# h moved through memory, two tiles' work on VectorE re-placed, and a seventh group with two matmuls

### Which function is being tuned?

```python
attn_in = tanh(einsum('bsd,da->bsa', hidden, W1) + b1)
scores = einsum('bsa,a->bs', attn_in, v)          # masked by prompt type, softmax
pooled = einsum('bjl,bld->bjd', p, hidden) / cnt
...
h = (pooled - mu) * rsqrt(var + EPS) * ln_gamma + ln_beta
y = silu(h @ dequant(fc1_q, fc1_scales) + fc1_bias)   # 512 -> 2048
z = y @ dequant(fc2_q, fc2_scales) + fc2_bias         # 2048 -> 512
out = x + pooled + 0.5 * z
```

### What was edited?

The normalised h is written to a buffer of its own (e1[0], free after the weights are made), in batches from 2 on in an order in which each 32-column block is contiguous. Four transfers store it to memory and four load it back turned by blocks. The normalisation no longer waits for the residual addition. The transposes of h start one slot earlier, gamma and beta of its second to fourth part too. The conversion y_hi of tile 5 goes from ScalarE to VectorE, tile 9's y_lo is computed ahead of the normalisation, and group 7 becomes a two-matmul group with a rescale behind it.

```diff
@@ -23,10 +23,10 @@
     ND = D // P
     NF = F // P
     UNITS1 = ((0, 2), (2, 3), (3, 4), (4, 6), (6, 8), (8, 10), (10, 12), (12, 16))
-    UNITS2 = ((0, 1), (1, 2), (2, 3), (3, 4), (4, 5), (5, 6), (6, 8), (8, 9), (9, 12), (12, 16))
-    WHOLE = (0, 3, 5, 9, 10, 11)
+    UNITS2 = ((0, 1), (1, 2), (2, 3), (3, 4), (4, 5), (5, 6), (6, 7), (7, 8), (8, 9), (9, 12), (12, 16))
+    WHOLE = (0, 3, 5, 7, 9, 10, 11)
     EARLY = 3
-    SEGMENTS = ((1, 3, 3), (4, 5, 5), (6, 9, 9))
+    SEGMENTS = ((1, 3, 3), (4, 5, 5), (6, 7, 7), (8, 9, 9))
     NZ = NJ * len(WHOLE)
     NROWS = 2 * ND + NF + 2 + ND * NF
     NG = NF // ND
@@ -133,6 +133,7 @@
         z_ratio = sb("z_ratio", [P, EARLY, D])
         z_ratios = [z_ratio[:, j, :] for j in range(EARLY)] + [e1[1][:, j, :] for j in range(len(WHOLE) - EARLY)]
         units_dram = nc.dram_tensor("units_dram", [NF + len(WHOLE), D], F32, kind="Internal").ap()
+        h_dram = nc.dram_tensor("h_dram", [P // Q, P, NJ * P], F32, kind="Internal").ap()
         QC = 2 * Q
         NC = D // QC
         s2_c, m2_c, i2_c = (h_rows[0:QC, 1 + n, 0:NF * NC].rearrange("p (k j) -> p k j", k=NF) for n in range(3))
@@ -201,6 +202,7 @@
         xt_tr = sem("xt_tr")
         cols_in = [sem(f"cols_in{s}") for s in range(ND)]
         turned = sem("turned")
+        h_out = [sem(f"h_out{j}") for j in range(P // Q)]
         h_moved = sem("h_moved")
         h_turned = sem("h_turned")
         xt_hi = sem("xt_hi")
@@ -271,10 +273,12 @@
         PE_TURN = {24: [("TH", 0), ("TH", 1)], 25: [("TH", 2)], 26: [("TH", 3)]}
         ACT_TURN = {24: [("HF", 0)], 25: [("HF", 1)], 26: [("HF", 2)], 27: [("HF", 3)]}
         DVE_TURN = {25: [("SPLITH", 0)], 26: [("SPLITH", 1)], 27: [("SPLITH", 2)], 28: [("SPLITH", 3)]}
-        ACT_MOVED = {24: [("AFFINE", 0)], 25: [("AFFINE", 1)], 26: [("AFFINE", 2)], 27: [("AFFINE", 3)]}
-        DVE_MOVED = {24: [("TURNH", 0), ("TURNH", 1), ("TURNH", 2), ("TURNH", 3)], 25: [("SPLITH", 0)], 26: [("SPLITH", 1)],
+        ACT_MOVED = {24: [("AFFINE", 0), ("AFFINE", 1)], 25: [("AFFINE", 2)], 26: [("AFFINE", 3)]}
+        DVE_MOVED = {23: [("TURNH", 0), ("TURNH", 1)], 24: [("TURNH", 2), ("TURNH", 3)], 25: [("SPLITH", 0)], 26: [("SPLITH", 1)],
                      27: [("SPLITH", 2)], 28: [("SPLITH", 3)]}
         DELAY = 4
+        Y_CAST = 5
+        Y_SOON, SOON_AT = 9, 16
 
         PE_FIRST = [("USUM", 0), ("U", 0), ("DSUM", 0), ("PZ", 0), ("PZ", 1), ("PZ", 2), ("PZ", 3)]
         ACT_FIRST = [("XT", 0), ("XT", 1), ("XT", 2), ("XT", 3), ("XSH", 0), ("TANH", 0), ("XSH", 1), ("TANH", 1),
@@ -286,7 +290,7 @@
 
 
         DVE_LATE = {0: [("L2", 1), ("D1", 4)], 1: [("D2", 2)], 2: [("D2", 3)], 3: [("L2", 2), ("D1", 6)], 4: [("D2", 4)],
-                    5: [("D2", 5)], 6: [("L2", 4)], 7: [("D1", 8)], 8: [("D2", 6)], 10: [("L2", 6)], 11: [("D1", 10)], 12: [("D2", 8)],
+                    5: [("D2", 5)], 6: [("L2", 4)], 7: [("D1", 8)], 8: [("D2", 6)], 9: [("D2", 7)], 10: [("L2", 6)], 11: [("D1", 10)], 12: [("D2", 8)],
                     14: [("L2", 8)], 15: [("D1", 12)], 16: [("D2", 9)], 19: [("D2", 12)], 22: [("L2", 12)]}
         ACT_LATE = {2: [("W2", 2)], 5: [("W2", 4)], 9: [("W2", 6)], 13: [("W2", 8)], 20: [("W2", 12)]}
 
@@ -342,6 +346,12 @@
 
             hi, lo = ((part_hi, part_lo), (coef, u_rows))[s % 2]
             return first_xt(s) if is_first(a) else (xt_rows[s], hi[:], lo[:])
+
+        normal = e1[0][:].rearrange("p j d -> p (j d)").rearrange("p (q j c d) -> p q j c d", q=P // Q, j=NJ, c=ND)
+
+        def normal_rows(J):
+
+            return normal[:, :, J, :, :].rearrange("p q c d -> p c q d")
 
         def w1_views(k0):
 
@@ -434,12 +444,15 @@
             load_ratios(e1[1][:, 0:len(WHOLE) - EARLY, :], EARLY, len(WHOLE))
 
             def move_h(a):
-                rows = scratch[:, 0:NJ * D].rearrange("p (n d) -> p n d", d=P)
+                rows = e1[0][:].rearrange("p j d -> p (j d)").rearrange("p (q e) -> p q e", q=P // Q)
+                columns = h_cols[:].rearrange("p n d -> p (n d)").rearrange("p (i e) -> p i e", i=P // Q)
                 sp.wait_ge(h_ready, a * NJ + NJ)
-                for i in range(P // Q):
-                    for j in range(P // Q):
-                        piece = slice(j * Q, (j + 1) * Q)
-                        sp.dma_start(h_cols[piece, :, i * Q:(i + 1) * Q], rows[i * Q:(i + 1) * Q, :, piece]).then_inc(h_moved, 16)
+                for j in range(P // Q):
+                    sp.dma_start(h_dram[j, :, :], rows[:, j, :]).then_inc(h_out[j], 16)
+                for j in range(P // Q):
+                    sp.wait_ge(h_out[j], (a - 1) * 16)
+                    sp.dma_start(columns[j * Q:(j + 1) * Q, :, :],
+                                 h_dram[j, :, :].rearrange("(i q) e -> q i e", q=Q)).then_inc(h_moved, 16)
 
             def turn(b, p):
 
@@ -683,7 +696,7 @@
                             y_hi_part(b + ahead, k)
                     for ahead, name, n in cond_steps(b, i, ACT_PLAN, ACT_TURN, ACT_MOVED):
                         steps[name](b + ahead, n)
-                    if i % 4 == 0:
+                    if i % 4 == 0 and i // 2 + 1 != Y_CAST:
                         y_hi_part(b, i // 2 + 1)
                     if is_first(b):
                         for name, k0 in ACT_LATE.get(i, []):
@@ -799,8 +812,10 @@
                     self.wait()
 
             def turn_columns(a, s, p, ch):
-                if s == 0 and by_pe(a - 1):
-                    dve.wait_ge(h_tr, a * ND)
+                if s == 0:
+                    dve.wait_ge(res_added, a * NJ)
+                    if by_pe(a - 1):
+                        dve.wait_ge(h_tr, a * ND)
                 dve.wait_ge(cols_in[s], a * 64)
                 v.transpose(xt_rows[s], x_cols[s][:]).then_inc(turned, 1)
 
@@ -915,15 +930,21 @@
 
             def normalise(a, _, p, ch):
                 for J in range(NJ):
-                    dve.wait_ge(res_added, a * NJ + (J + 1))
-                    v.tensor_scalar(pooled[J], pooled[J], mv[:, J, 0:1], rstd[1][:, J:J + 1], ALU.subtract,
+                    if is_first(a):
+                        dve.wait_ge(res_added, J + 1)
+                        o, i = pooled[J], pooled[J]
+                    elif by_pe(a):
+                        o, i = e1[0][:, J, :], pooled[J]
+                    else:
+                        o, i = normal_rows(J), pooled[J].rearrange("p (c q d) -> p c q d", c=ND, q=P // Q)
+                    v.tensor_scalar(o, i, mv[:, J, 0:1], rstd[1][:, J:J + 1], ALU.subtract,
                                     ALU.mult).then_inc(h_ready, 1)
 
             def turn_h(a, c, p, ch):
                 if c == 0:
-                    dve.wait_ge(h_moved, (a - 1) * 256)
-                chunk = h_cols[:].rearrange("p (j c) n -> p j c n", j=NJ)[:, :, c, :]
-                v.transpose(by_block(h_rows[:, c, :]), chunk).then_inc(h_turned, 1)
+                    dve.wait_ge(h_moved, (a - 1) * 64)
+                chunk = h_cols[:].rearrange("p n d -> p (n d)").rearrange("p (i j c d) -> p c j i d", i=P // Q, j=NJ, c=ND)[:, c]
+                v.transpose(h_rows[:, c, :].rearrange("p (j i d) -> p j i d", j=NJ, d=Q), chunk).then_inc(h_turned, 1)
 
             def split_h(a, c, p=None, ch=None):
                 dve.wait_ge(h_affine, a * ND + (c + 1))
@@ -962,6 +983,11 @@
                 dve.wait_ge(yhi_done, b * NF + k + 1)
                 v.tensor_tensor(y_lo[k % 2][:], y_f[k % 2][:], f32(y_hi[k % 2][:]), ALU.subtract).then_inc(split_done, 1)
 
+            def cast_y(b, k):
+                dve.wait_ge(silu_done, b * NF + k + 1)
+                dve.wait_ge(fc2_done, b * NF + (k - 1))
+                v.tensor_copy(y_hi[k % 2][:], y_f[k % 2][:]).then_inc(yhi_done, 1)
+
             def rescale_z(b, k, r):
                 if r < NJ - 1:
                     dve.wait_ge(z_part, z_part_count(b, k, r))
@@ -984,7 +1010,9 @@
                 for i in range(SLOTS):
                     if i % 4 == 3 and i < SLOTS - 1:
                         split_y(b, (i + 1) // 2)
-                    if i % 4 == 1:
+                    if i % 4 == 1 and (i // 2 + 1 != Y_SOON or is_first(b)):
+                        if i // 2 + 1 == Y_CAST:
+                            cast_y(b, Y_CAST)
                         split_y(b, i // 2 + 1)
                     if (i - 1) // 2 in WHOLE:
                         for r in (2 * ((i - 1) % 2), 2 * ((i - 1) % 2) + 1):
@@ -995,7 +1023,11 @@
                         finish(b, p, 0)
                         finish(b, p, 1)
                     for ahead, name, n in cond_steps(b, i, DVE_PLAN_FIRST if is_first(b) else DVE_PLAN, DVE_TURN, DVE_MOVED):
+                        if name == "H" and not is_first(b):
+                            split_y(b, Y_SOON)
                         steps[name](b + ahead, n, p if ahead == 2 else 1 - p, chains[ahead])
+                    if is_last(b) and i == SOON_AT:
+                        split_y(b, Y_SOON)
                     if is_first(b):
```

(2 more changed lines are left out.)

### What does the profiler show before the change?

How to read it: one execution, slowest core, us unless ns; L and a number is a source line. 1 busy time by engine, 2 the same in 40 slices (tenths; PEclk the granted TensorE clock), 3 DMA queues, 4 the chain that set the end, 5 groups by cost and what they waited for, 6 DMA issues and landing times.

```text
span 1325.4 us, 20199 instructions
## 1 busy us (share of the span) xinstructions
PE 1290.2 (97%) x5851; PEld 992.9 (75%) x5851; DVE 1069.8 (81%) x2063; ACT 1009.2 (76%) x1661; POOL 201.5 (15%) x166
## 2 busy tenths in 40 slices
PE   7888999999999999999999999999999999999998
PEld 5665877777777777777777777777777777777787
DVE  6999888888788788888888788888878888888744
ACT  3676777877787887778877788877787877778775
POOL 3302111030301203011030301203021020301100
PEclk7999999999999999999999999999999999999999
DMA  7962103131140322213131230313213031230100
GB/s 226 229 217 32 65 15 66 49 64 65 29 101 1 64 65 49 81 17 66 47 64 66 35 94 1 65 66 57 72 19 80 32 64 65 38 90 1 33 32 32
DMA packets 274235, 84.54 MB, mean 64 GB/s; under 512 B 250026, under 2 KB 250692, under 8 KB 273604
## 3 DMA queue, kind: packets, MB, share of 16 engines
q1 hardware_dynamic: 272944, 82.96, 26.4%
q10 hardware_dynamic: 1172, 0.08, 0.1%
HBM read 51.47 MB, written 16.86 MB: 52 GB/s over the span
## 4 chain that ended last, share of the span: by engine, by line
PE 73%; DVE 13%; ACT 6%; issue 4%; SPq 2%; DMA 1%; ACTq 0%; DVEq 0%
PE y_ps L1182 14%; PE z_ps L1210 14%; PE y_ps L1183 13%; PE z_ps L1213 13%; PE z_ps L1212 8%; SPq L442 2%; DVE scratch L919 2%; ACT y_ps L658 2%; ACT L603 1%; DVE z_ps L972 1%; PE a_ps L1141 1%; PE a_ps L1092 1%; DVE y_lo L963 1%; PE a_ps L1093 1%; PE a_ps L1094 1%
## 5 line engine op out<-in xcount | busy, mean ns | idle before, releaser
L658 ACT ACTIVATE y_ps<-y_ps,ratio 128x512 f32<-128x512 f32 x768 | 474.1, 657 | 153.9 <-PE y_ps L1183 152.1
L1210 PE MATMUL z_ps<-w_hi,y_hi 128*128 128x512 f32 x1024 | 414.0, 404 | 11.4 <-DVE z_ps L972 7.4
L1182 PE MATMUL y_ps<-hT_hi,w 128*128 128x512 f32 x1016 | 409.2, 403 | 7.7 <-ACT y_ps L658 5.3
L1213 PE MATMUL z_ps<-w_hi,y_lo 128*128 128x512 f32 x1024 | 400.8, 391 | 0.0
L1183 PE MATMUL y_ps<-hT_lo,w 128*128 128x512 f32 x1016 | 397.5, 391 | 0.0
L963 DVE TENSOR_TENSOR y_lo<-y_f,y_hi 128x512 fp32r<-128x512 f32 x256 | 198.8, 777 | 146.1 <-ACT y_hi L571 144.9
L1210 PEld LDWEIGHTS z_ps<-w_hi,y_hi 128*128 128x128 f32 x1024 | 192.7, 188 | 84.9 <-issue 25.6
L1182 PEld LDWEIGHTS y_ps<-hT_hi,w 128*128 128x128 f32 x1016 | 191.1, 188 | 86.3 <-ACT y_ps L658 33.4
L1212 PE MATMUL z_ps<-w_lo,y_hi 128*128 128x512 f32 x640 | 249.8, 390 | 0.0
L652 ACT ACTIVATE y_f<-y_ps,vec_cols,mant 128x512 f32<-128x512 f32 x256 | 185.1, 775 | 73.8 <-PE y_ps L1183 73.4
L493 POOL TENSOR_TENSOR x<-x,scratch 128x512 f32<-128x512 f32 x64 | 91.6, 1434 | 941.6 <-ACT scratch L632 941.6
(11 more groups left out here) (207 smaller groups left out, 1166.3 us busy)
## 6 DMA issues: line engine op xcount, KB each, us to landing
x<-in_x_dram SPq DMA_DIRECT2D x64, 256.0 KB, 3.2
out_dram<-x SPq DMA_DIRECT2D x64, 256.0 KB, 2.7
x_cols<-in_x_dram SPq DMA_DIRECT2D x240, 64.0 KB, 2.2
h_cols<-scratch SPq DMA_DIRECT2D x224, 64.0 KB, 2.1
fc_codes<-in_L_ffn_fc_q_dram SPq DMA_DIRECT2D x8, 1024.0 KB, 12.5
fc_scaled<-units_dram SPq DMA_DIRECT2D x4, 1024.0 KB, 17.8
e<-powers_dram SPq DMA_DIRECT2D x3, 1024.0 KB, 15.6
h_rows<-powers_dram SPq DMA_DIRECT2D x1, 1024.0 KB, 10.8
```

The source lines that it names most:

```text
L658: nc.scalar.activation(y_ps[k % 2][:], y_ps[k % 2][:], ACT.Copy, scale=ratio[:, c * NF + k:c * NF + k + 1]).then_inc(scaled, 1)
L1182: mm(o, w, hT_hi[:, c, :], start=(c == 0), stop=False, skip_group_check=True)
L1210: mm(z_ps[r][:], y_hi[k % 2][:, rows], w2_hi[:, k, :], start=(k == 0), stop=False, skip_group_check=True)
L1213: last = mm(z_ps[r][:], y_lo[k % 2][:, rows], w2_hi[:, k, :], start=False, stop=(k == NF - 1 or k in WHOLE), skip_group_check=True)
```

### How fast was the old version?

| what | value |
|---|---|
| runs | 1329.35, 1325.57, 1329.46 us, median 1329.35 |
| profiled execution's own time | 1327.16 us |
| its span | 1325.4 us, granted clock 0.992 |
| TensorE busy | 1290.2 us (97%), 5851 matmuls |
| VectorE busy | 1069.8 us (81%) |
| ScalarE busy | 1009.2 us (76%) |
| GpSimd busy | 201.5 us (15%) |
| chain that ended last | TensorE 73%, VectorE 13%, ScalarE 6%, issue 4%, SyncE 2% |
| transfers | 84.54 MB in 274235 packets, 250026 of them under 512 B |

### Faster or slower?

The edit saved 1.6% of the run time.

The changed kernel took 1305.43 us as the median of four runs (1304.03 to 1307.53), the kernel before 1327.69 us beside it. The ratio is 0.9835 with a 95% interval of 0.982 to 0.9849: 22.3 us came off. The profiled execution took 1305.83 us, its span was 1303.9 us at a granted clock of 0.993.

A forecast was written before the change was run, and what follows sets the result against it. TensorE was taken to set the pace, busy 97% of the span with matmuls every 0.23 us. The terms summed as 1329.35 - 14.7 - 7 + 4 = 1311.7 us; predicted 1312 us, between 1303 and 1323.

The forecast's parts named there:

- the 64 matmuls that group 7 drops: On TensorE's path: four matmuls fewer per batch, each shortening the stream by the 0.23 us spacing, 14.7 us off.
- Computing tile 9's low part ahead of the normalisation: VectorE before group 9: group 7's four new rescales fall into the same stretch and stand before it, so counted nothing.
- The move of h: Eight transfers and sooner transposes: off the path, last transfer lands before TensorE asks for h, before as after; 0.
- The strongest way to the other side: VectorE behind around statistics and new rescales: TensorE stands 2.5 us a batch, 0.9 saved; 1353 us; slower by over 0.3%: 0.05.
- Tile 5's conversion off ScalarE: Exponential stretch: 0.6 us a batch leaves ScalarE; a fifth to a quarter of TensorE's 33.4 us rescale waits, 7 us off.
- Two microseconds for late rescales at group 8: Steady batches: VectorE's added rescales come late at group 8, 2 us lost.
- The 2 us for the start: Batch 0, where VectorE also prepares weights and has least room for the added rescales: 2 us lost.

### Why was the prediction right in the sum and wrong in its parts?

The forecast was 1312 us, between 1303 and 1323; 1305.4 us were measured, 22.3 us less than before where some 17 us were forecast. The main cause of the result is the 64 matmuls that group 7 drops. Taking group 7 back out of the changed kernel cost 15.0 us of the 22.3 us, and the traces show 0.91 us less per batch in the two slots where its matmuls stood, four times the 0.23 us spacing, out of 1.59 us by which a batch became shorter. The forecast had 14.7 us for this.

What failed is that it took the parts one by one and gave two of them zero. That the sum still came near is in part luck.

- Computing tile 9's low part ahead of the normalisation was counted as nothing, since the new rescales fall into the same stretch. They do, and that is why the move matters: with tile 9's low part behind the normalisation again the otherwise changed kernel took 1326.4 us, 21 us more, and TensorE started group 9 2.05 us after the start of its last matmul, where it followed at 0.22 us with the move. The forecast weighed the rescales against the move; it ought to have laid VectorE's queue out in order. Group 7 alone, put into the kernel before, moved the start of the low part from 1.8 to 3.4 us behind the start of slot 17, in the mean of 14 batches: 0.7 us because the rescales delay VectorE and 0.9 us because TensorE gets there sooner without the four matmuls. The normalisation, of 1.9 us, was the piece that could change places with it.
- The move of h was called off the path, because its last transfer lands before it is wanted before and after. In both kernels that nearly holds: VectorE waits 0.7 us in all for it before, 3.9 us after. But the changed kernel with h moved by the old sixteen transfers, and its transposes at their old slots, took 1355.0 us, and with the eight through memory at the same old slots 1306.6 us. The slack of the old move was nearly gone: its last transfer landed at 609.3 us and the transposes began at 609.5 us in a batch of the kernel before. In the changed kernel, counted from the first exponential sums on TensorE in slot 9, the normalisation ends 1.0 us later (26.2 us against 25.2 us), and slot 24 begins 1.3 us sooner (35.6 us against 36.9 us): 2.3 us of slack are gone, and the faster move made up for them. It is group 7 that takes most of them: in the changed kernel without it the normalisation ends at 25.5 us and slot 24 begins at 37.0 us.
- Group 7 was given its 14.7 us as if it stood alone. Put alone into the kernel before it made that slower, 1342.9 us against 1327.2 us. The strongest way to the other side that the forecast named, TensorE standing at the new rescales, at 1.6 us a batch net, is what happened then, at 1.1 us a batch net, for the low part of tile 9 behind the rescales.
- Tile 5's conversion off ScalarE was given 7 us, a share of the 33.4 us that TensorE's loads waited for ScalarE's rescales. It was mis-sized, and by the wrong wait. The slot it concerns became 0.28 us shorter in a batch, some 4 us in 15 batches, and putting it back cost 1.6 us, which the measurement doesn't tell from nothing. The waits for the rescales fell to 22.1 us and stayed at 22.0 us when tile 5 alone was put back, so something else lowered them; what the move took away was a wait for ScalarE's silu, 11.4 us before and 2.5 us after, 10.6 us with tile 5 put back.
- Two microseconds for late rescales at group 8 didn't come: slot 16 took 2.27 us in both kernels. The 2 us for the start can't be told from the spread of the runs: at the start of batch 1 (the second) the changed kernel was 2.1 us behind the kernel before, but the run with tile 9's low part late, which does the same work up to there, was 0.1 us behind.

So the moves without group 7 are worth 6.8 us (1320.4 us against 1327.2 us), group 7 without them minus 15.7 us, and both together 22.3 us: some 31 us of interaction that a sum of single terms can't have. The sum came out near because the moves were there to take the harm away, which the forecast had not shown, and because the terms for tile 5 (too much) and for the late rescales (a loss that didn't come) lie on opposite sides. Not tried: whether later slots for the transposes would have let the sixteen transfers do, and what each move gives without group 7. The trace of the changed kernel without group 7 points to several places: slot 10 is 0.28 us shorter than before, slot 17 0.28 us, slots 25 and 26 0.34 us, and slots 18 to 21 are 0.62 us longer.

### What carries over to other kernels?

When work is shifted from the busiest engine onto another in a software pipeline, don't price the shift by busy shares: write down the other engine's queue around the new work in order, and find each result behind it that has a fixed consumer slot (here tile 9's low part and the turn of h). A change of order that looks worth nothing before the shift can be what the shift's gain hangs on, so test such parts by taking them out of the whole, and not only by adding them alone. A move that lands just in time counts as critical as soon as anything ahead of it grows.

### What was not expected of the hardware?

A stop of TensorE can cost more than its length. With h moved by sixteen transfers in the otherwise changed kernel, a stop of TensorE of 1.67 us (2.05 us from start to start) was followed by about three microseconds at a granted clock of 0.50: eight matmuls took 3.35 us from 623.80 to 627.15 us, where 0.23 us each would make 1.8 us, so that 1.5 us were added to the stop. A gap of the same 2.05 us at slot 17, in the run with tile 9's low part behind the normalisation, had no such sequel: that trace records no matmul at the lower clock from batch 1 on. Nor had a longer one, of 3.00 us, in batch 3 of the run with sixteen transfers. So the length of the stop alone doesn't decide it, and what does stays open.

The old move of h was slow by its issues. Each 64 KB transfer of 128-byte pieces from SBUF to SBUF landed in 2.1 us, but SyncE took 0.63 us to give one out, sixteen times. The loads of 256 KB took 0.30 to 0.37 us to give out and 4.5 us to land. The number of pieces doesn't explain the 0.63 us by itself: the loads of x_cols in the same traces, also 64 KB in 128-byte pieces but from memory, took 0.35 us to give out and landed in 2.2 us. The Trainium skill, "DMA: Bandwidth & Descriptors", section "Why small descriptors are slow (HBM only)", says that SBUF to SBUF transfers are spared the penalty of small pieces. The 2.1 us don't contradict it, but beside the 2.2 us of the same pieces from memory no run here shows a penalty that they were spared.
